# Weight sums, statistics and resolvents on other engines in a macaron block with an S4 convolution

### What is the reference?

```python
def _qlinear(x, q, scale, A, Bm):
    w = (q.astype(jnp.float32) - Q_ZERO) * (scale * Q_STEP)[:, None]
    return jnp.einsum('bsh,oh->bso', x, w) + LR_SCALE * (x @ A @ Bm)
def _L0_ffn_ref(x, ...):
    g = _qlinear(x, gate_q, gate_scale, gate_A, gate_B)
    u = _qlinear(x, up_q, up_scale, up_A, up_B)
    return _qlinear(jax.nn.silu(g) * u, down_q, down_scale, down_A, down_B)
def _s4_kernel(Lambda, p, q, B, Ct, step, L):
    Omega = jnp.exp(-2j * jnp.pi * (jnp.arange(L) / L))
    g = 2.0 / step * ((1.0 - Omega) / (1.0 + Omega))
    denom = g[:, None] - Lambda[None, :]
    cauchy = lambda v: (v[None, :] / denom).sum(-1)
    ...                       # four Cauchy sums, combined, inverse FFT
x = x + 0.5 * _L0_ffn_ref(_layernorm(x), ...)
x = x + _L0_attn_ref(_layernorm(x), ...)     # convolution with K, plus D * u
x = x + 0.5 * _L0_ffn_ref(_layernorm(x), ...)
```

### Which lines change?

The four fp16 weight sums (two blocks of 1376 columns each) leave Pool and become eight VectorE instructions of one block each: four in blocks 8 and 9 of tile 0, two in its down stage, two in blocks 2 and 4 of tile 1. Pool computes the two resolvents of the S4 kernel in their place. `s4_vectors` moves behind the fourth pass's split, both reciprocals behind the last down addition of tile 0. One layer-norm statistic per block is taken in blocks 0, 1, 5 and 6 instead of two in block 0, and the statistics of the convolution's fourth row group are taken in block 7 of the next tile. The steps that depend on them move by one block. The sign of a resolvent goes into the vectors.

```diff
--- before.py
+++ after.py
@@ -240,6 +240,7 @@
         s_bread = sem("s4_b_copied")
         s_exp = sem("s4_step_exp")
         s_res = sem("s4_resolvents_ready")
+        s_vectors = sem("s4_vectors_ready")
         s_cauchy = sem("s4_cauchy_mm")
         s_phase = sem("s4_phase_ready")
         s_toep = sem("s4_toeplitz_mm")
@@ -415,7 +416,7 @@
                     for i in range(TS):
                         p_transpose(n + 1, i)
                 if n == 0:
-                    sp.wait_ge(s_res, 1)
+                    sp.wait_ge(s_res, 2)
                     sp.dma_start(tab, tab_d.rearrange("c (k p) m -> p c k m", p=P)).then_inc(s_tab, 16)
                 if n > TILES:
                     stores(n - 1)
@@ -479,15 +480,10 @@
                 link(pool.tensor_tensor(dsq[:, 1, :], den[:, 1, :], den[:, 1, :], ALU.mult))
                 pool.tensor_tensor(dsq[:, 0, :], dsq[:, 0, :], dsq[:, 1, :], ALU.add).then_inc(s_den, 1)
 
-            def weight_sums():
-
-                pool.wait_ge(s_gcast, len(CHUNKS))
-                pool.wait_ge(s_ucast, len(CHUNKS))
-                for i, (o, a, b, op) in enumerate(((S1, GATE1, GATE2, ALU.add), (S3, UP1, GATE1, ALU.subtract),
-                                                   (S2, S1, UP1, ALU.subtract), (S4, UP2, S2, ALU.subtract))):
-                    if i >= 2:
-                        pool.wait_ge(s_wsum, (1, 3)[i - 2])
-                    pool.tensor_tensor(w[:, o:o + 2, :], w[:, a:a + 2, :], w[:, b:b + 2, :], op).then_inc(s_wsum, 1)
+            def s4_resolvents():
+                pool.wait_ge(s_inverse, 2)
+                pool.tensor_tensor(res[:, 0, :], den[:, 0, :], dsq[:, 1, :], ALU.mult).then_inc(s_res, 1)
+                pool.tensor_tensor(res[:, 1, :], den[:, 1, :], dsq[:, 1, :], ALU.mult).then_inc(s_res, 1)
 
             def conv_rstds(c):
 
@@ -538,7 +534,7 @@
                                    ALU.add, ALU.mult).then_inc(s_dcast, 1)
             ln_rstd(1, 2, 3)
             s4_norms()
-            weight_sums()
+            s4_resolvents()
             ln_rstd(2, 0, 1)
             z_low(2, 0, 0)
             ln_rstd(2, 2)
@@ -557,12 +553,11 @@
                     ln_rstd(n + 1, 0, 1)
                 for m in range(M - 1):
                     h_split(n, m)
-                    if more and m == 3:
+                    if more and m == 4:
                         z_low(n + 1, 0, 0)
                         ln_rstd(n + 1, 2)
-                    if more and m == 4:
+                    if more and m == 5:
                         z_low(n + 1, 0, 1)
-                    if more and m == 5:
                         ln_rstd(n + 1, 3)
                     if c is not None and m in (6, 8):
                         conv_low(c * TS + (m - 6) // 2)
@@ -694,8 +689,8 @@
                         h_high(n, m - 1)
                     if n == 0 and m in (0, 2, 4):
                         cast_up(1 + m // 2)
-                    if n + 1 == FAST and 2 <= m <= 5:
-                        z_high(n + 1, 0, m - 2)
+                    if n + 1 == FAST and 3 <= m <= 6:
+                        z_high(n + 1, 0, m - 3)
 
             def fast_blocks(n, c):
                 for m in range(M):
@@ -716,8 +711,8 @@
                         .then_inc(f.t12, 1)
                     if m:
                         sum_silu(n, m - 1)
-                    if n + 1 < N2 and 2 <= m <= 5:
-                        z_high(n + 1, 0, m - 2)
+                    if n + 1 < N2 and 3 <= m <= 6:
+                        z_high(n + 1, 0, m - 3)
                     if c is not None and m in (1, 7, 9):
                         conv_norm(c * TS + (1, 7, 9).index(m))
                     if c is not None and m in (6, 8, 10):
@@ -851,17 +846,15 @@
 
             def z_step(n, m):
 
-                if m == 0:
-                    ln_stats(n, 0, 1)
-                elif m == 4:
-                    ln_stats(n, 2)
-                elif m == 6:
-                    ln_stats(n, 3)
-                elif m in (1, 8):
+                if m in (0, 1):
+                    ln_stats(n, m)
+                elif m in (5, 6):
+                    ln_stats(n, m - 3)
+                elif m in (2, 8):
                     z_apply(n, m // 8)
-                elif m in (2, 9):
+                elif m in (3, 9):
                     z_differences(n, m // 9)
-                elif m in (3, 10):
+                elif m in (4, 10):
                     z_sums(n, m // 10)
 
             def p_split(n, i):
@@ -929,15 +922,20 @@
                                        dtmp[:, b, :], ALU.mult, ALU.add).then_inc(f.dsum, 1)
                 dve.wait_ge(f.dsum, k + 1)
                 V.tensor_tensor(X[:, s, :], X[:, s, :], dsum[:, :], ALU.add).then_inc(f.x_out, 1)
-                if n < TILES:
-                    dve.drain()
-                    V.bn_stats(c_stats[:, :], X[:, s, :])
-                    dve.drain()
-                    V.bn_aggr(c_meanvar[:, :], c_stats[:, :]).then_inc(c_agg, 1)
-                    dve.wait_ge(c_agg, s + 1)
-                    V.tensor_scalar(c_nmean[:, s:s + 1], c_meanvar[:, 0:1], -1.0, None, ALU.mult)
-                    V.tensor_scalar(c_veps[:, s:s + 1], c_meanvar[:, 1:2], EPS, 1.0 / Z_SCALE ** 2,
-                                    ALU.add, ALU.mult).then_inc(c_var, 1)
+                if n < TILES and j < 3:
+                    conv_stats(n, j)
+
+            def conv_stats(n, j):
+
+                s = n * TS + j
+                dve.wait_ge(f.x_out, s + 1)
+                V.bn_stats(c_stats[:, :], X[:, s, :])
+                dve.drain()
+                V.bn_aggr(c_meanvar[:, :], c_stats[:, :]).then_inc(c_agg, 1)
+                dve.wait_ge(c_agg, s + 1)
+                V.tensor_scalar(c_nmean[:, s:s + 1], c_meanvar[:, 0:1], -1.0, None, ALU.mult)
+                V.tensor_scalar(c_veps[:, s:s + 1], c_meanvar[:, 1:2], EPS, 1.0 / Z_SCALE ** 2,
+                                ALU.add, ALU.mult).then_inc(c_var, 1)
 
             def plain_blocks(n):
                 for m in range(M):
@@ -954,14 +952,20 @@
                             down_a()
                         if m in (3, 5, 6, 7):
                             ln_apply(1, (3, 5, 6, 7).index(m))
+                        if m in (8, 9):
+                            weight_sum(m - 8, 0, 1)
                     else:
                         if m == 0:
                             dve.wait_ge(s_xrest[1], 16)
                         z_step(n + 1, m)
+                        if m == 7:
+                            conv_stats(n - 1, 3)
                         if m in (1, 2, 3):
                             s4_sums(m - 1)
                         if m in (4, 5):
                             s4_roots(m - 4)
+                        if m in (2, 4):
+                            weight_sum(3, (m - 2) // 2)
                         if 6 <= m <= 9:
                             s4_phase(m - 6)
                     if m < M - 1:
@@ -974,6 +978,8 @@
                         gate_scaled(n, m - 1)
                     if n + 1 < N2:
                         z_step(n + 1, m)
+                    if m == 7 and n - 1 < TILES:
+                        conv_stats(n - 1, 3)
                     if m:
                         dve.wait_ge(f.lr_up, block(n, m - 1) + 1)
                         h_product(n, m - 1, up_sums(m - 1))
@@ -997,7 +1003,7 @@
                 pd_split(n, 2)
                 down_add(n, 1)
                 if n == 0:
-                    s4_vectors()
+                    weight_sum(2, 0, 1)
                 if s4:
                     s4_diagonal()
                     s4_maximum()
@@ -1006,8 +1012,6 @@
                     conv_add(c * TS + 1)
                 down_read(n, 2)
                 down_add(n, 2)
-                if n == 0:
-                    s4_inverse(0)
                 if s4:
                     s4_scale()
                 if c is not None:
@@ -1017,6 +1021,8 @@
                 pd_split(n, 3)
                 if c is not None:
                     conv_add(c * TS + 3)
+                if n == 0:
+                    s4_vectors()
                 if s4:
                     s4_split()
                 if more:
@@ -1024,8 +1030,8 @@
                 down_read(n, 3)
                 down_add(n, 3)
                 if n == 0:
+                    s4_inverse(0)
                     s4_inverse(1)
-                    s4_resolvents()
 
             def low_rank_a():
 
@@ -1084,19 +1090,24 @@
                                            ALU.mult, ALU.add)
                     link(V.scalar_tensor_tensor(w1[:, 4 + 2 * i:6 + 2 * i], rr[:, 1, :], lr, vt[:, 1, :],
                                                 ALU.mult, ALU.subtract))
-                V.tensor_scalar(w2[:, 0:4], w1[:, 4:8], -1.0, None, ALU.mult)
-                V.tensor_copy(w2[:, 4:8], w1[:, 0:4])
+                V.tensor_copy(w2[:, 0:4], w1[:, 4:8])
```

(21 more changed lines are left out.)

### What does the profiler show before the change?

How to read it: one execution, slowest core, us unless ns; L and a number is a source line. 1 busy time by engine, 2 the same in 40 slices (tenths; PEclk the granted TensorE clock), 3 DMA queues, 4 the chain that set the end, 5 groups by cost and what they waited for, 6 DMA issues and landing times.

```text
span 614.4 us, 12055 instructions
## 1 busy us (share of the span) xinstructions
PE 569.2 (93%) x4602; PEld 434.3 (71%) x4602; DVE 423.9 (69%) x765; ACT 304.7 (50%) x745; POOL 251.2 (41%) x245
## 2 busy tenths in 40 slices
PE   2799919899998999989999899999999999999997
PEld 2544607544757887778877788778887789778985
DVE  6578896778648885678945978449765588455634
ACT  3666301366413885148831687218861386337621
POOL 4338990021200577016750377304870166304410
PEclk9989968999999999999999999999999999999999
DMA  8990300120430008200190003700064200722001
GB/s 289 375 335 3 69 0 10 48 99 1 90 40 10 1 19 150 33 9 2 20 175 10 5 3 58 140 10 2 15 110 75 78 1 2 126 76 75 1 1 69
DMA packets 86009, 40.48 MB, mean 66 GB/s; under 512 B 74593, under 2 KB 78881, under 8 KB 85953
## 3 DMA queue, kind: packets, MB, share of 16 engines
q1 hardware_dynamic: 85136, 39.59, 27.0%
q10 hardware_dynamic: 816, 0.14, 0.1%
HBM read 17.43 MB, written 4.19 MB: 35 GB/s over the span
## 4 chain that ended last, share of the span: by engine, by line
PE 77%; DVE 13%; issue 5%; ACT 3%; DVEq 1%; DMA 1%; SPq 0%; ACTq 0%
PE banks L1352 27%; PE banks L1273 24%; PE banks L1333 9%; PE banks L1315 5%; PE banks L1485 4%; PE banks L1238 3%; PE banks L1292 1%; DVE hT L893 1%; PE banks L1468 1%; PE banks L1309 1%; DVE banks L908 1%; DVE ring L928 1%; DVE work L887 1%; DVE X L931 1%; DVEq L805 1%
## 5 line engine op out<-in xcount | busy, mean ns | idle before, releaser
L1352 PE MATMUL banks<-xT,w 128*128 128x256 f16 (+1 forms) x1848 | 222.7, 273 | 1.3 <-DVE ring L928 1.3
L1273 PE MATMUL banks<-dw,hT 128*128 128x256 f16 (+3 forms) x1408 | 186.2, 287 | 14.3 <-DVE hT L893 14.3
L1352 PEld LDWEIGHTS banks<-xT,w 128*128 128x128 f16 (+1 forms) x1848 | 182.2, 100 | 22.1 <-issue 1.8
L1273 PEld LDWEIGHTS banks<-dw,hT 128*128 128x128 f16 (+1 forms) x1408 | 135.8, 98 | 50.2 <-DVE hT L893 15.2
L887 DVE SCALAR_TENSOR_TENSOR work<-banks,work 128x512 f32<-128x512 f32 (+1 forms) x88 | 60.6, 688 | 64.5 <-PE banks L1315 38.5
L443 POOL TENSOR_TENSOR rstd<-veps,minus_half 128x1 f32<-128x1 f32 x32 | 19.6, 616 | 171.1 <-DVE veps L808 170.9
L1333 PE MATMUL banks<-xT,w 128*128 128x512 f16 (+1 forms) x336 | 80.6, 385 | 2.3 <-ACT work L644 2.0
L512 POOL TENSOR_SCALAR hT<-work 128x512 f16<-128x512 f32 x60 | 37.3, 621 | 100.6 <-DVE work L887 100.6
L515 POOL TENSOR_TENSOR hT<-work,hT 128x512 f16<-128x512 f32 x60 | 69.5, 1158 | 5.0
L1333 PEld LDWEIGHTS banks<-xT,w 128*128 128x128 f16 (+1 forms) x336 | 33.4, 101 | 43.0 <-ACT work L644 3.8
L522 POOL TENSOR_TENSOR z<-zs,z 128x1024 f16<-128x1024 f32 (+1 forms) x24 | 46.9, 1964 | 26.9 <-ACT z L669 26.9
(11 more groups left out here) (161 smaller groups left out, 697.7 us busy)
## 6 DMA issues: line engine op xcount, KB each, us to landing
out_x<-X SPq DMA_DIRECT2D x16, 256.0 KB, 2.4
X<-in_x SPq DMA_DIRECT2D x1, 2048.0 KB, 14.2
ring<-in_tables SPq DMA_DIRECT2D x1, 2048.0 KB, 9.2
ring<-in_gate_q_t SPq DMA_DIRECT2D x2, 768.0 KB, 12.0
hT<-in_up_q_t SPq DMA_DIRECT2D x2, 768.0 KB, 12.1
work<-in_b SPq DMA_DIRECT2D x2, 688.0 KB, 9.0
X<-in_x SPq DMA_DIRECT2D x4, 256.0 KB, 5.4
X<-in_x SPq DMA_DIRECT2D x1, 1024.0 KB, 13.3
```

What stands on the lines that cost most here:

```text
L1273: last = mm(acc(j)[:, 1 - c, 0:width], hT[0:rows[m], m, a, j * P:(j + 1) * P], dw[0:rows[m], m, src], start=(m == 0 and a == 0), stop=(m = ...
L1352: last = mm(dst[0:r, 0:HH], w[:, blocks + k, cols], xT[:, a, 2 * op + k, :], start=(first and k == 0 and a == 0), stop=(k == 1 and a == 1) ...
```

### How fast was the old version?

| what | value |
|---|---|
| median of three executions | 616.82 us |
| profiled execution, its own time | 616.48 us |
| its span | 614.4 us |
| TensorE matmuls busy | 569.2 us (93%) |
| VectorE busy | 423.9 us (69%) |
| ScalarE busy | 304.7 us (50%) |
| Pool busy | 251.2 us (41%) |

### What happened to the run time?

The edit saved 3.4% of the run time.

| kernel | median us | all executions | ratio to before |
|---|---|---|---|
| before | 614.20 | 611.24 to 616.82 (4) | |
| changed | 592.97 | 592.55 to 594.17 (4) | 0.966, 95% interval 0.960 to 0.972 |

The profiled execution took 592.96 us, its span 591.2 us.

The account below looks back on a forecast made before the run. TensorE was taken to bound the kernel (93% busy). The terms gave 616.8 - 14.3 - 4.1 + 0.5 + 1.5 + 2.5 = 602.9, set to 601.5 us because one of three times lay 5.2 us below the median; range 596 to 607.

Parts of the forecast that it names:

- the shutting out as well as its place: End of first tile: VectorE's 17.00 us low-half subtraction and Pool's four fp16 sums, 21.84 us, hold each other up.
- TensorE's wait alone, 14.3 us: Down product of the first tile: TensorE's wait for two low-half subtractions, 14.3 us, is removed.
- a late low half: End of the first tile: last low half there near 78, about when TensorE asks; 0 to 1 us lost.
- the rest of the down stage: Down stage, first tile: third sum pair replaces small vector arithmetic, 1.73 us reciprocal leaves the low-rank split's way; about even.
- The base: Starting time of the forecast sum for the whole kernel: 616.8 us, with one of three times 5.2 us below the median.
- The price of a sum: VectorE sums of 1376 columns: 1.8 us each at most, estimated from 0.68 us for 512 columns; four take 7.3 us.
- The second tile: Second tile, VectorE the busy engine: two more sums and deferred statistics, about 4.7 us, meet full blocks; 2.5 us charged.
- The tile boundaries: Tile boundaries: statistics leaving them free the gate sums that low-rank products wait for; at most 4.1 us saved, five waits.
- The Cauchy products: After the last down addition: reciprocals, then Pool's two products from 1.03 us each, make them wait 1 to 2 us.

### Why the change was worth more than predicted

The main cause of the gain is the sums. On Pool they were four instructions of 5.4 us, one behind the other, 21.84 us from the end of the first tile on. While they ran, VectorE's subtractions with both inputs in SBUF didn't get through: one took 17.00 us instead of 0.68, the next 4.49, and TensorE waited 14.3 us. Moved alone to VectorE they brought the kernel from 613.0 to 601.6 us; put back alone into the changed kernel they cost 15.8 us. This part of the prediction was right, the shutting out as well as its place. The long subtraction began at 69.80 us, 0.4 us ahead of the first sum, while Pool was still at the step ahead of the sums, and the sum followed that step without a gap:

```profile
68.97 1.27 POOL L480 TENSOR_TENSOR ring<-ring 64x512 f32<-64x512 f32 x1
```

The Trainium skill, SBUF — State Buffer, section Who interferes with whom, calls the port pair that VectorE shares with GpSimd (Pool) an exclusive lock, and says that a VectorE instruction with two SBUF inputs contends with a GpSimd instruction that reads SBUF. The traces agree: with the sums on Pool cut into eight pieces of 2.79 us, each waiting for the one ahead, small VectorE instructions on SBUF tensors were held 2.7 to 2.8 us at a time, and one that read a PSUM bank took its usual 0.69 us. That kernel took 608.4 us, for the low halves got through but the small S4 arithmetic was held instead, and TensorE waited 11.0 us behind it.

The step that failed is the price of removing that hold-up. The prediction took off TensorE's wait alone, 14.3 us, charged 0.5 us for a late low half and called the rest of the down stage even: 13.8 us in all. The down stage of tile 0 lost 18.5 us. The terms one by one:

- **The base.** The prediction began from 616.8, the median of three executions. The kernel before takes mostly either 610.6 to 612.0 or 616.4 to 617.2 us; the median of four was 614.2, of nineteen on another chip 613.0. Against the shorter group the change saves about 18 us, against the longer about 24. The wait of 14.3 us belongs to the longer group: with a wait added on Pool an execution of 610.9 us had 10.9 us of it, and the prediction's sum from 611.5 with that wait gives 601 again. So the base alone doesn't explain the miss. Of the 23.2 us between the two profiled spans 3.3 lie ahead of the first down product and aren't the change's.
- **Only the wait was priced, not the clock behind it.** The prediction took off 14.3 us. The products behind the two waits ran mostly at the lower of TensorE's two levels, 1.2 and 2.4 GHz: ten took 2.63 us, twice what they take at the higher, and so on, 2.2 us in all. The windows of the kernel before (start and end, length, busy us of each engine, granted clock, DMA share, GB/s):

```profile
68.20:86.86 18.66, 9.43 (x75) 7.19 (x74) 17.75 (x3) 1.87 (x3) 18.50 (x6) 0.88 0.32 57
86.86:97.00 10.14, 5.07 (x30) 3.29 (x31) 6.08 (x6) 2.00 (x11) 5.18 (x1) 0.54 0.00 0
97.00:112.80 15.80, 13.71 (x119) 10.19 (x120) 13.00 (x40) 2.60 (x18) 0.00 (x0) 1.00 0.07 13
112.80:157.70 44.90, 44.73 (x215) 21.29 (x214) 35.11 (x95) 26.43 (x45) 6.41 (x6) 1.00 0.14 49
```

- **The order of the down stage, called "about even".** It was worth 1.8 us: with a reciprocal of 1.73 us gone from ahead of the low-rank split, TensorE no longer waits there. With the sums moved but the reciprocal left, that wait grew to 3.3 us. Wait, clock and split make 18.3 of the 18.5 us that the down stage of tile 0 lost.
- **The price of a sum.** 1.8 us was scaled from an fp32 instruction, 0.68 us for 512 columns. One sum of 1376 fp16 columns took 0.87 us (median of eight) and two together 1.64; one pair took 2.75, and why wasn't followed, as Pool was busy beside another pair too. The Trainium skill, VectorE: DVE Perf Modes, section Mode 2×_1P, says that 16-bit operands pass two to a cycle, for two-input operations too; by that the trace agrees, with some 1600 columns per us against 750. The last low half was there 3 us before TensorE wanted it, so the 0.5 us charged for it weren't paid.
- **The second tile.** The prediction called VectorE its busy engine and charged 2.5 us for what was added to it. In the last row above, of the kernel before, TensorE was busy 44.73 of 44.90 us and VectorE 35.11, so VectorE had room: the changed kernel showed 0.9 us of waits for it there.
- **The tile boundaries.** The prediction took off at most 4.1 us, the waits there; tiles 2 to 6 shrank by 4.6 us, and putting the statistics back lengthened them by 4.4. Putting them back cost 7.9 us in all: the statistics of the first tile's fourth row group also stood ahead of the reciprocals, and the second tile grew by 2.5 us, which the prediction left out.
- **The Cauchy products,** charged 1.5 us for Pool's resolvents, cost more: 0.8 us of waiting and 1.5 us at the lower clock. With the resolvents back on VectorE that stretch was 2.5 us shorter in the trace, though the medians (593.0 and 592.6) don't separate. This is the one term that missed on the other side.

Together: the prediction's terms took 13.9 us off, the spans of the two profiled executions differ by 23.2. The 9.3 us between are 4.7 in the down stage of tile 0 (18.5 instead of 13.8), 3.3 ahead of it, 0.9 at the boundaries (4.6 and 0.4 instead of 4.1) and 0.4 in the second tile (3.6 paid instead of 4.0). The median then fell 3 us below the range. How the 3.3 us are spread over the other executions isn't known.

### What carries over to other kernels?

When a VectorE instruction takes many times its usual length, look at what Pool runs at that moment: long Pool instructions without a wait between them hold VectorE's SBUF-to-SBUF work for their whole run. Cutting them frees one instruction and can hold the next such ones: here it won 4.6 us, and moving them away 11.5. Price a TensorE wait with the products behind it, in the clock that the rows show. Take the base from more than three executions if their times fall into two groups, with the waits of a trace from the same group, and the price of an instruction from one with its own element type.

### What did the runs show of the hardware?

- VectorE didn't get in between Pool instructions that followed without a wait: single subtractions lasted 15.5, 15.6 and 17.0 us, over three sums of 5.4 us, and ended where the fourth waited for a semaphore. With a wait between the pieces, of 2.79 us, no hold was longer than 4.2 us.
- A vector instruction on 64 partitions and 2 columns is held like a large one: 2.83 us for what takes 0.22. It was a TENSOR_SCALAR with one tensor as input, so not only two-input instructions are held.
- A wait of 0.35 us ahead of the Cauchy products left the clock alone (eight products at 1.90 us), one of 0.82 us was followed by eight at 3.39 and one of 2.05 by eight at 3.60. One execution of each doesn't show that the length of the wait decides. Early in the first tile TensorE waited 2.03 us in the kernel before and in three variants of it; the eight products behind took 3.39 us in the one and 1.90 in the three.
